# A vision tower on one core: turns and routing at the end of a half group, a root in six steps, and four dense matmuls ahead of each pair's scores in the second and third attention

### What is the reference?

```python
h = tokens(x)                                          # 16x16 patches, 192 channels, 37 tokens an image
h = layernorm(h + neighbourhood_attention(layernorm(h)))    # first attention, heads of 16
y = h + causal_attention(layernorm(h))                 # second attention, heads of 16
h = layernorm(h + y + capacity_moe(layernorm(y)))      # top 2 of 8 experts, 296 slots an expert
h = layernorm(h + h + diag_masked_attention(h))        # third attention, heads of 16, no layernorm ahead
for i in range(4):                                     # fourth to seventh attention, heads of 64
    h = h + attention(rmsnorm(h), bias)
    n = rmsnorm(h)
    y = relu(n @ wi[i]) @ wo[i]
    if i in (1, 3):                                    # routed: top 2 of 8 experts by logits
        y = y + sum_over_experts(cw * (gelu(n @ w1) @ w2))
    h = h + y
out = layernorm(previous + rmsnorm(h))                 # previous: h ahead of the loop
```

### Which lines change?

Four things change. The turns `A` of the next block and of the next stage, and the logits and counts, move to slots 2 and 5, behind `PV` at the end of a half group; in attentions that follow a routed stage they start later. The logits of the first seven groups and the counts of the first six take banks of the ring `ps_proj` and no longer of `ps_score`. The reciprocal root has a new seed and two longer steps: six GpSimd operations where there were nine, and nine VectorE operations where there were twelve (plus the seed). In the second and third attention four matmuls of 128 x 128 weights with 512 columns, on weights that are already in SBUF, go ahead of each pair's scores into the first of its two score banks, which the mask then overwrites (twelve ahead of the first pair; in the third attention only for the first nine groups).

```diff
@@ -46,7 +46,8 @@
 TP = TG + TG % 2
 CX = 2 * 128
 TL = 112
-RSQRT_SEED = 1597463007.0
+RSQRT_SEED = 1595932665.0
+RSQRT_K1, RSQRT_K2 = 0.703952253, 2.38924456
 
 
 NEIGH, CAUSAL, DIAG, T5 = 0, 1, 2, 3
@@ -222,54 +223,61 @@
     return out
 
 
-COMB_AT = {0: ((3, 0), (4, 2)), 1: ((5, 1), (6, 5)), 2: ((7, 3),), 3: ((8, 1),), 4: ((9, 1),), 5: ((10, 1),)}
+COMB_AT = {0: ((3, 0), (4, 1)), 1: ((5, 1), (6, 4)), 2: ((7, 4),), 3: ((8, 1),), 4: ((9, 1),), 5: ((10, 1),)}
+TURN_AT = {(4, 5): 0, (5, 2): 1, (5, 5): 2, (7, 5): 3, (8, 2): 4, (8, 5): 5, (9, 2): 6, (10, 2): 7}
+TURN_AT_LATE = {(3, 2): 0, (5, 2): 1, (5, 5): 2, (6, 2): 3, (8, 2): 4, (8, 5): 5, (9, 2): 6, (10, 2): 7}
+LOGIT_AT = {(5, 2): 0, (5, 5): 1, (6, 2): 2, (8, 2): 3, (8, 5): 4, (9, 2): 5, (10, 2): 6}
+COUNT_AT = {(5, 5): 0, (6, 2): 1, (6, 5): 2, (8, 5): 3, (9, 2): 4, (9, 5): 5}
+LOGITS_AHEAD, COUNTS_AHEAD = len(LOGIT_AT), len(COUNT_AT)
 
 
 def att_fill(a, g, last_stage, follower):
 
     s = ATTS[a]
-    ffn_next = follower[0] == "ffn"
+    late = last_stage in COMBINED
     slots = [[] for _ in range(6)]
     if 2 <= g:
         slots[0].append(("OT", g - 2, s.vparts - 1))
+    if late:
+        for c, k in COMB_AT.get(g, ()):
+            slots[k].append(("prev", ("COMB", c)))
+            if c + GAT_RING < G:
+                slots[k].append(("prev", ("GAT", c + GAT_RING)))
     if g < G:
         b = BLOCK_OF[g]
         i = g - BLOCKS[b][0]
         if b + 1 < NB:
             g0, n = BLOCKS[b + 1]
-            if i == 0:
-                slots[3].append(("A", g0))
-            if i == 1:
-                for k, x in zip((0, 3), range(g0 + 1, g0 + n)):
-                    slots[k].append(("A", x))
-            if i:
-                sixth = s.qk // 6
-                for k, slot in enumerate((4, 5) if i == 1 else (1, 2, 4, 5)):
-                    first = (k if i == 1 else k + 2) * sixth
-                    slots[slot] += [("QK", b + 1, j) for j in range(first, first + sixth)]
+            places = [(0, 5), (1, 2), (1, 5)] if late else [(0, 2), (0, 5), (1, 2)]
+            for k, (at, slot) in enumerate(places[:n]):
+                if at == i:
+                    slots[slot].append(("A", g0 + k))
+            where = [(2, k) for k in range(6)] if late else [(1, 3), (1, 4), (2, 0), (2, 1), (2, 3), (2, 4)]
+            sixth = s.qk // 6
+            for k, (at, slot) in enumerate(where):
+                if at == i:
+                    slots[slot] += [("QK", b + 1, j) for j in range(k * sixth, (k + 1) * sixth)]
     if g + 1 < G:
         for j in range(s.vparts):
             slots[(1, 4)[j]].append(("V", g + 1, j))
-    if 2 <= g:
-        slots[2].append(("Y", g - 2))
-    if last_stage in COMBINED and g < G:
-        for c, k in COMB_AT.get(g, ()):
-            slots[k].append(("prev", ("COMB", c)))
-            if c + GAT_RING < G:
-                slots[k].append(("prev", ("GAT", c + GAT_RING)))
+    for k in (2, 5):
+        turn_at = TURN_AT_LATE if late else TURN_AT
+        if follower[0] == "ffn" and (g, k) in turn_at:
+            slots[k].append(("next", ("A", turn_at[(g, k)])))
+        if k == 2 and 2 <= g:
+            slots[k].append(("Y", g - 2))
+        if follower[0] == "ffn" and follower[1] in SPARSE:
+            if (g, k) in LOGIT_AT:
+                slots[k].append(("next", ("L", LOGIT_AT[(g, k)])))
+            if (g, k) in COUNT_AT:
+                slots[k].append(("next", ("CNT", COUNT_AT[(g, k)])))
     if a == DIAG and g >= 3:
-        slots[4].append(("N2", g - 3))
-    if ffn_next and 3 <= g < G:
-        slots[3].append(("next", ("A", g - 3)))
-        if follower[1] in SPARSE and g >= 4:
-            slots[2].append(("next", ("L", g - 4)))
-            if g >= 5:
-                slots[5].append(("next", ("CNT", g - 5)))
-    if not ffn_next and g == G - 1:
-        for x in range(3):
-            slots[1 + x].append(("next", ("A", x)))
-    if not ffn_next and g == G:
-        slots[3] += [("next", x) for x in first_block(follower[1])]
+        slots[5].append(("N2", g - 3))
+    if follower[0] == "att":
+        slots[2] += {G - 2: [("next", ("A", 0))], G - 1: [("next", ("A", 2))]}.get(g, [])
+        slots[5] += {G - 2: [("next", ("A", 1))]}.get(g, [])
+        if g == G:
+            slots[3] += [("next", x) for x in first_block(follower[1])]
     r = LOAD0[follower]
     if a == DIAG:
         slots[5] += {2: [("W1", r)], 9: [("W1", r + 1)], 10: [("W1", r + 2)]}.get(g, [])
@@ -446,6 +454,8 @@
         key = (st, *step)
         if step[0] in ("TOK", "Q", "K", "QK", "V", "OT", "Y", "U"):
             proj[key] = len(proj)
+        elif step[0] == "L" and step[1] < LOGITS_AHEAD or step[0] == "CNT" and step[1] < COUNTS_AHEAD:
+            proj[key] = len(proj)
         elif step[0] == "S" and st[1] != NEIGH:
             for e in range(2):
                 score[(*key, e)] = len(score)
@@ -501,6 +511,7 @@
 FIN_AT = {_step[1]: _i for _i, _step in enumerate(_s for _, _s in PROGRAM if _s[0] == "FIN")}
 TABLE_F = [_f for _f in SPARSE if _f]
 NORM_RING = 6
+DENSE = {CAUSAL: 4, DIAG: 4}
 FW_RING = 2
 PATCH_RING = 2
 
@@ -1033,6 +1044,12 @@
                         for j in (s.qk - 2, s.qk - 1):
                             proj_out((st, "QK", b, j))
                     t0 = (g - BLOCKS[b][0]) * TP
+                    if a in DENSE and g < (9 if a == DIAG else G):
+
+                        full = w1_hi[:, LOAD0[st] % W_RING, :, :].rearrange("p c n -> p (c n)")
+                        for _ in range(DENSE[a] * (3 if p == 0 and g == 0 else 1)):
+                            pe.matmul(banks[0], full[:, 0:128], full[:, 0:512], start=True, stop=True,
+                                      skip_group_check=True)
                     if s.pe_mask:
                         for bank in banks:
                             pe.matmul(bank[0:TG, 0:3 * TG], identb[:], maskb[:, a, :, :].rearrange("p h k -> p (h k)"),
@@ -1094,22 +1111,22 @@
                     turn(st, step[1])
                 elif kind == "L":
                     g = step[1]
-                    bank = score_bank(key)
+                    bank, full = (proj_bank(key), proj_full) if key in PROJ else (score_bank(key), score_full)
                     pe.wait_ge(xt_ready, TURNED[(st, "A", g)] + 1)
                     terms = [(xa_hi, gate_hi, 0), (xa_hi, gate_lo, 0), (xa_lo, gate_hi, 0), (xb, gate_hi, 1),
                              (xb, gate_lo, 1)]
                     for i, (src, w, c) in enumerate(terms):
                         last = pe.matmul(bank[0:TG, 0:E], src[:, g, 0:TG], w[:, c, WG[f], :], start=(i == 0),
                                          stop=(i == len(terms) - 1))
-                    last.then_inc(score_full, 1)
+                    last.then_inc(full, 1)
                 elif kind == "CNT":
 
-                    bank = score_bank(key)
+                    bank, full = (proj_bank(key), proj_full) if key in PROJ else (score_bank(key), score_full)
                     at = SCATTERS.index((f, step[1]))
                     pe.wait_ge(hot_ready, at + 1)
                     pe.matmul(bank[0:TG, 0:E], before_m, both[:, at % 2, :], start=True, stop=True)
                     pe.matmul(bank[0:TG, E:2 * E], ones_m, both[:, at % 2, :], start=True,
-                              stop=True).then_inc(score_full, 1)
+                              stop=True).then_inc(full, 1)
                 elif kind == "X":
                     turn_rows(st, step[1])
                 elif kind == "U":
@@ -1313,13 +1330,17 @@
             def norm(st, kind, g):
                 n = NORMS[(st, kind, g)]
                 m = n % NORM_RING
-                v, r, t = var[:, m:m + 1], rs[:, m:m + 1], tmp[:, 0:1]
+                v, r = var[:, m:m + 1], rs[:, m:m + 1]
                 pool.wait_ge(stats_ready, n + 1)
 
-                for _ in range(3):
-                    link(pool.tensor_scalar(t, r, r, v, ALU.mult, ALU.mult))
-                    link(pool.tensor_scalar(t, t, -3.0, r, ALU.add, ALU.mult))
-                    link(pool.tensor_scalar(r, t, -0.5, None, ALU.mult))
+                z, t, u = [tmp[:, k:k + 1] for k in range(3)]
+                link(pool.tensor_scalar(z, r, r, v, ALU.mult, ALU.mult))
+                link(pool.tensor_scalar(t, z, -RSQRT_K2, r, ALU.add, ALU.mult))
+
+                link(pool.tensor_scalar(z, t, t, v, ALU.mult, ALU.mult))
+                link(pool.tensor_scalar(u, z, 0.375 * RSQRT_K1 ** 4, -1.25 * RSQRT_K1 ** 2, ALU.mult, ALU.add))
+                link(pool.tensor_scalar(u, u, z, 1.875, ALU.mult, ALU.add))
+                link(pool.tensor_scalar(r, u, t, -RSQRT_K1, ALU.mult, ALU.mult))
                 mean, xg, xng = mv[:, m, 0:1], x[:, g, :], xn[0:TG, g, 0:C]
 
                 def centred(dst, src):
@@ -1590,11 +1611,15 @@
                     else:
                         link(dve.tensor_scalar(v, last_mv[:, a:b, 1], LN_EPS, None, ALU.add))
```

(18 more changed lines are left out.)

### What does the profiler show before the change?

One profiled execution on the slowest core, in us unless ns is written; L12 is line 12 of the kernel. 1 busy time (PEld: TensorE's weight loads), 2 busy tenths in 40 slices (PEclk: granted clock), 3 DMA queues, 4 the chain that ended last, 5 costly groups with the idle time before them and its releaser, 6 DMA issues.

```text
span 2380.8 us, 35685 instructions
## 1 busy us (share of the span) xinstructions
PE 1929.0 (81%) x12440; PEld 1771.6 (74%) x12440; DVE 1134.8 (48%) x3201; ACT 797.9 (34%) x1907; POOL 731.6 (31%) x1831
## 2 busy tenths in 40 slices
PE   7992988886838997888878889967888888889980
PEld 7991977766827786778878778866787877879880
DVE  2441434443336445564455643434665555643336
ACT  1220232223313333443433334423343333324430
POOL 3471422231056552224422320043433622330011
PEclk8896555557956657898987789987898988789995
DMA  3077000003410000001000046640001000025641
GB/s 111 18 235 231 14 4 11 12 23 114 158 32 18 1 27 11 1 5 47 14 1 12 12 127 203 200 154 13 4 1 39 26 1 9 13 86 186 198 134 32
DMA packets 77414, 151.03 MB, mean 63 GB/s; under 512 B 6345, under 2 KB 56627, under 8 KB 77142
## 3 DMA queue, kind: packets, MB, share of 16 engines
q1 hardware_dynamic: 70902, 136.49, 18.0%
q0 software_dynamic: 6336, 12.26, 1.8%
HBM read 108.67 MB, written 41.05 MB: 63 GB/s over the span
## 4 chain that ended last, share of the span: by engine, by line
PE 55%; DVE 15%; issue 14%; DMA 6%; POOL 4%; ACT 4%; SPq 3%; DVEq 0%; POOLq 0%; ACTq 0%
PE ps_proj L1010 9%; PE ps_o L1065 8%; PE ps_pt L984 6%; PE ps_proj L1085 5%; PE ps_score L1156 5%; DMA w_in<-w_all_dram 5%; PE ps_score L1043 4%; PE ps_proj L1023 4%; PE ps_proj L1139 4%; PE ps_proj L937 2%; SPq L813 2%; DVE prob L1425 2%; DVE negmax L1424 2%; ACT probt L1250 1%; ACT w_hi L1271 1%
## 5 line engine op out<-in xcount | busy, mean ns | idle before, releaser
L1320 POOL TENSOR_SCALAR tmp<-rs,var 111x1 f32<-111x1 f32 x462 | 181.7, 393 | 857.2 <-DVE rs L1396 825.7
L1156 PE MATMUL ps_score<-w,hid 128*112 128x192 f32 (+2 forms) x1680 | 315.2, 341 | 10.3 <-DVE x L1699 4.6
L1156 PEld LDWEIGHTS ps_score<-w,hid 128*112 128x112 f32 (+2 forms) x1680 | 285.5, 184 | 13.7 <-issue 6.7
L1250 ACT ACTIVATE probt<-ps_pt 111x333 f32<-111x333 f32 x308 | 138.3, 449 | 417.9 <-PE ps_pt L984 413.8
L984 PE MATMUL ps_pt<-const,prob 111*111 111x111 f32 x924 | 207.3, 346 | 86.0 <-ACT probt L1250 81.8
L984 PEld LDWEIGHTS ps_pt<-const,prob 111*111 111x111 f32 x924 | 152.5, 230 | 130.4 <-issue 63.6
L1065 PEld LDWEIGHTS ps_o<-v,probt 111*111 111x111 f32 x1584 | 237.4, 236 | 1.4 <-issue 0.5
L1065 PE MATMUL ps_o<-v,probt 111*111 111x65 f32 (+1 forms) x1584 | 229.7, 301 | 0.0
L1261 ACT ACTIVATE hid<-ps_proj 128x224 f32<-128x224 f32 (+2 forms) x360 | 133.9, 382 | 272.6 <-PE ps_proj L1139 262.8
L1308 POOL DMA_INDIRECT tin<-rows_out,idx x66 | 67.5, 1023 | 497.9 <-issue 382.9
L1043 PE MATMUL ps_score<-qk 64*111 64x111 f32 (+1 forms) x1584 | 139.8, 320 | 38.8 <-DVE logit L1616 22.3
(11 more groups left out here) (214 smaller groups left out, 4367.1 us busy)
## 6 DMA issues: line engine op xcount, KB each, us to landing
w_in<-w_all_dram SPq DMA_DIRECT2D x66, 768.0 KB, 4.4
w<-w_all_dram SPq DMA_DIRECT2D x50, 576.0 KB, 5.1
rows_in<-w_lo SPq DMA_DIRECT2D x1, 12320.0 KB, 62.0
rows_out<-w_lo SPq DMA_DIRECT2D x1, 9240.0 KB, 85.0
tin<-rows_in SPq DMA_DIRECT2D x36, 224.0 KB
rows_out<-tout SPq DMA_DIRECT2D x36, 168.0 KB
patch<-patches_dram SPq DMA_DIRECT2D x11, 333.0 KB, 3.0
wo<-wo_all_dram SPq DMA_DIRECT2D x6, 576.0 KB, 3.9
```

The costliest lines, as they stand in the source:

```text
L1156: last = pe.matmul(bank[0:n, 0:C], hid[:, i % 2, m, at:at + n], w2[:, slot, m, :], start=(m == 0), stop=(m == FC - 1))
L1250: act.activation(probt[:, n % 4, :, :], ps_pt[0:TG, 0:3 * TG].rearrange("p (c n) -> p c n", c=3), ACT.Copy).then_inc(pt_taken, 1)
L1320: link(pool.tensor_scalar(t, r, r, v, ALU.mult, ALU.mult))
```

### What were the times without the change?

| | before |
|---|---|
| time, median of 3 runs | 2379.68 us (2367.67 to 2398.29) |
| profiled execution: its time, its span | 2382.7 us, 2380.8 us |
| mean granted TensorE clock | 0.786 of full speed |
| PE busy | 1929.0 us (81%) x12440 |
| VectorE (DVE) busy | 1134.8 us (48%) x3201 |
| ScalarE (ACT) busy | 797.9 us (34%) x1907 |
| GpSimd (POOL) busy | 731.6 us (31%) x1831 |

### What happened to the run time?

Faster: a run takes 9.9% less time than it did.

| | before | after |
|---|---|---|
| time, median | 2383.20 us of 4 runs (2367.67 to 2398.29) | 2174.68 us of 4 runs (2140.23 to 2193.13) |
| profiled execution: its time, its span | 2382.7 us, 2380.8 us | 2193.13 us, 2191.2 us |
| mean granted TensorE clock | 0.786 | 0.834 |

The ratio of after to before is 0.9015, with a 95% interval of 0.8898 to 0.9131. The profiled execution is the slowest of the four: its clock fell early in the first attention, and the second attention starts at 315 us instead of 302, so later stages are compared by their lengths.

What follows compares the result with a forecast made beforehand. It took TensorE at half clock as the bound where the change acts. From 2383.20 us it took about 60 for dense matmuls, 25 for moved turns and routing and about 1 for the root: 2295 us, range 2225 to 2365.

Steps and rivals of the forecast that it cites:

- The two large terms: About 60 us saved by the dense matmuls around the second and third attention, and 25 us by moving turns, logits and counts.
- the 60 us for the dense matmuls: Second attention 150 us instead of 180, third 167 instead of 190; with the stretches on either side, about 60 us saved.
- the same sum: The time before, less about 60 us for dense matmuls, 25 us for moved turns and routing, about 1 us for the root.
- most of a turn's wait moves rather than goes, so I take a quarter, 25 us: Later attentions: waits of 25.7 and 11.2 us in 460 us, three such stretches; a quarter saved, 25 us.
- The forecast had the clock at 0.9: Second and third attention: dense matmuls lift TensorE's granted clock from 0.54 and 0.63 to about 0.9.
- Their own price: TensorE time of the added dense matmuls at full clock: 22 us in the second attention, 18 us in the third.
- The way named to the other side: Dense matmuls too few to hold the clock, cost 81 us; kernel takes 2435 us; chance of slower by over 2%: 0.08.
- read as a clock problem: Second attention: TensorE busy 158.9 of 180 us at a granted clock of 0.54, so bound by TensorE at half clock.
- about a microsecond forecast: Shorter root takes three of nine GpSimd operations from each norm; worth about a microsecond, at the end of the kernel.
- mostly off the path: The GpSimd operations that the shorter root removes from each norm were said to be mostly not on the kernel's critical path.

### Why was the prediction wrong?

The forecast was 2295 us (2225 to 2365); the kernel takes 2174.68, ratio 0.9015 [0.8898, 0.9131]. The direction was right. The two large terms were both wrong, one far too high and the other far too low, so their errors partly cancelled: with the 60 us for the dense matmuls at nothing, the same sum would have said about 2355 us.

**The main cause.** The gain comes from the new places of turns and routing and from the routing's new banks. At several turns TensorE waited for VectorE, which reached the turn only behind the softmax of a pair of scores (the longest such wait took 4.4 us), and a logit in a score bank held up the next scores until VectorE had taken it. With the next block's turns and projections alone put back the kernel took 2239.36 us, with the logits and counts alone put back into the score banks 2247.07 us, 65 and 72 us over the changed kernel (ratios 0.9366 and 0.9385 to the kernel before, where the changed kernel has 0.9015). The changed kernel without any dense matmul took 2168.52 us, ratio 0.9084 [0.9012, 0.9155], and so has the gain.

**The step that failed: "most of a turn's wait moves rather than goes, so I take a quarter, 25 us".** The four late attentions alone lost 133 us, from 749 to 616. The waits went, they did not move: in the fifth attention 14 us of waits for a turn became 0.3, and 11.2 us of waits behind a logit became 3.1 behind logits and counts. And the sum had no term for the clock in these attentions. Of the 133 us, 79 are idle time of TensorE (133 to 54 us) and 54 are the same work run faster: the granted clock was 0.82 to 0.87 before and 0.92 to 0.94 after, with no dense matmul there. In one place of the trace before, TensorE stood for 3.44 us, and the projections behind it ran at 0.28 us a step instead of 0.16 for six microseconds. For the logits and counts an effect on the clock is shown: back in the score banks they lowered the clock of the fifth and seventh attention from 0.92 to 0.83 and 0.82, and cost 23 and 24 us, 14 and 15 of them in TensorE's busy time. For the turns none is shown: the next block's turns, put back, cost mostly idle time (45 of 56 us), at an unchanged clock of 0.91 to 0.94. The fourth and sixth attention hold no logits or counts, and yet their clock rose from 0.87 and 0.86 to 0.93 and 0.94; what raised it stays open (19 of the 54 us).

**The dense matmuls: about 60 us forecast, nothing measured.** Alone on the kernel before they gave 2390.48 us, ratio 1.0026 [0.9984, 1.0068]. The forecast had the clock at 0.9; it came to 0.67 in the second attention and 0.77 in the third (0.53 and 0.63 before). Their own price was forecast well: by busy time times clock they added 24 us of full-clock work to the second attention (22 in the forecast). At 0.67 the gain and the price cancel in the second attention: 205 us with and without them. The way named to the other side, that they are too few to hold the clock, is what happened, only with a price that the clock paid back. In the changed kernel they are a loss in the second attention: it took 142 us without them (clock 0.73) and 163 with them (0.77), and 162 to 164 us in three other runs with them. The medians, 2168.52 and 2174.68 us, do not tell the two kernels apart.

**The second attention was read as a clock problem.** It was one, but the cure that worked was to take TensorE's stops away, and not to add work. Without dense matmuls its idle time fell from 24 to 8 us, its clock rose from 0.53 to 0.73, and it took 142 us instead of 205. The work was the same: 181.0 x 0.53 = 96 us at full clock before, 133.6 x 0.73 = 98 us then. That the stops alone held the clock there is argued and not shown: with the next block's turns put back TensorE stood for 16 us instead of 9, and its clock was 0.83 against 0.77 in the changed kernel. The Trainium skill, "TensorE: Matmul & The Clock Gate", section "A second HAM failure mode: psum-queue depth-cycling", describes a kernel in which TensorE idles for moments between groups of matmuls and its clock therefore swings between the two levels. This case's traces agree in the four late attentions of the two kernels, with 133 us idle at 0.82 to 0.87 and 54 us idle at 0.92 to 0.94; with the next block's turns put back they do not, as 99 us idle went with 0.91 to 0.94.

**The shorter root: about a microsecond forecast.** With the root of before in the changed kernel it took 2200.47 us, 26 us more by the medians (ratio 0.9214 [0.9147, 0.9281], wholly above the changed kernel's). The late attentions took 618 us against 616, so "mostly off the path" was right for them; but the stretches between and behind the attentions, which hold a stage's first norms, sum to 954 us with the old root and to 932 with the new one. A root takes 2.36 us instead of 3.30. TensorE's waits for a norm in these stretches fell by 5 of the 22 us (53.7 to 49.0) and its busy time by 8; the rest is not traced to a cause.

**What stays open.** Of the 133 us of the late attentions, the next block's turns and projections account for 56 and the routing's banks for 45 when each is undone alone (sums of 672 and 661 us against 616). The turns for the next stage cost 5 and 6 us when put back in the fourth and sixth attention, which one profile hardly shows. The place of the routing apart from its banks, the smaller moves (the combine steps, the third attention's last norms, the turns for a following attention), and what the parts cost together, were not tried. In the second attention the routing's banks explain 21 us; the rest of its way from 205 to 142 us has no part of its own that was isolated.

### What carries over to other kernels?

Before adding work to keep TensorE's clock up, look for the short stops in the stretches where it is low: in the late attentions taking away waits of up to 4.4 us gave 79 us of idle time, and 54 us more came by a higher clock, while 176 added matmuls gave nothing in the second and third attention. Place a step that needs an in-order engine's answer (a turn, a logit) so that the next user of its result or its bank comes half a group later, and give small side results a ring of banks that the main chain does not wait on. Added dense work is worth it only if the clock rises by more than the work does: 24 us on 96 is a quarter more work, and 0.53 to 0.67 is a quarter more clock.

### What was not expected of the hardware?

A busy TensorE can be left at half clock for long. In the first attention, where TensorE's program is the same in both kernels, the kernel before has in its windows of 60 us

```profile
120.00:180.00 60.00, 60.00 (x457) 55.80 (x456) 29.61 (x88) 17.70 (x42) 43.01 (x116) 0.91 0.75 241
...
240.00:300.00 60.00, 60.00 (x274) 55.05 (x274) 25.03 (x81) 14.10 (x37) 27.36 (x81) 0.50 0.03 10
```

and the profiled execution of the changed one

```profile
120.00:180.00 60.00, 60.00 (x264) 55.61 (x264) 18.89 (x54) 10.99 (x25) 19.46 (x50) 0.50 0.58 185
```

TensorE is busy in all of each window, and gets 0.91 or 0.50. Busy time in the profile does not foretell the clock; it has to be read beside it. The Trainium skill, "TensorE: Matmul & The Clock Gate", section "What's actually happening", says that the throttled state is the default and that activity releases it. The second attention with the dense matmuls added (0.53 to 0.67) agrees; these windows, busy throughout by the profile and granted 0.50, do not, and here the measurement decides.
